# Attention layer on one core: the projection to q and k in two halves, the k half moved behind the second unit's scores and maxima

**Profiler page.** The page is one execution under the profiler, slowest core; times in us unless marked ns, Lnnn a source line. Parts: engine busy times, 40 slices in busy tenths (PEclk is TensorE's granted clock), DMA queues, the critical chain, the costliest instruction groups (busy, mean ns, idle before and its releaser), DMA issues.

```text
span 850.7 us, 19871 instructions
## 1 busy us (share of the span) xinstructions
PE 729.7 (86%) x7341; PEld 421.5 (50%) x7366; DVE 731.3 (86%) x2198; ACT 525.6 (62%) x1054; POOL 244.1 (29%) x246
## 2 busy tenths in 40 slices
PE   3755888888989888898988889998879899999998
PEld 2522554433545444355544435643435566666665
DVE  7778889999998999998899999889973777777775
ACT  2621688888667878876888787788887222222221
POOL 5510344444443545433544543200000000000000
PEclk9955799999999999999999999999999999999999
DMA  6253001123140012224000222400002011111100
GB/s 212 56 139 95 11 3 32 46 64 89 52 126 2 27 51 64 80 62 119 9 26 27 67 76 83 121 10 3 2 15 75 13 50 50 50 50 50 50 26 25
DMA packets 52667, 46.94 MB, mean 55 GB/s; under 512 B 6774, under 2 KB 46297, under 8 KB 52572
## 3 DMA queue, kind: packets, MB, share of 16 engines
q1 hardware_dynamic: 50572, 43.37, 18.0%
q10 hardware_dynamic: 2000, 2.31, 0.9%
HBM read 28.61 MB, written 16.78 MB: 53 GB/s over the span
## 4 chain that ended last, share of the span: by engine, by line
PE 42%; DVE 35%; ACT 12%; DMA 4%; issue 3%; SPq 1%; ACTq 1%; POOL 0%; DVEq 0%; POOLq 0%
DVE maxj L879 12%; DVE mfull L883 10%; PE sc L1343 9%; ACT probs L764 9%; PE mx L1488 8%; PE mx L1207 5%; PE ov L1429 5%; DVE picked L1124 4%; PE mx L1343 4%; PE sc L1259 3%; PE mx L1232 3%; DMA xin<-in_L_attn_x_dram 2%; PE sc L1254 1%; PE mx L1399 1%; DVE parts L864 1%
## 5 line engine op out<-in xcount | busy, mean ns | idle before, releaser
L764 ACT ACTIVATE probs<-sc,escale 128x512 f32<-128x512 f32 (+1 forms) x640 | 378.9, 649 | 67.5 <-PE sc L1259 57.0
L627 POOL TENSOR_TENSOR wlook<-wlook,picked 128x484 f32<-128x484 f32 x144 | 177.9, 1242 | 247.0 <-DVE picked L1124 246.5
L879 DVE CUSTOM_DVE_ANT_0 maxj<-mx,causal 128x128 bf16<-128x128 f32 (+3 forms) x512 | 219.3, 485 | 11.6 <-PE mx L1232 9.8
L883 DVE TENSOR_REDUCE mfull<-mx 128x1 f32<-128x512 f32 x256 | 162.3, 683 | 18.1 <-PE mx L1232 17.6
L1429 PE MATMUL ov<-probs,vaug 128*32 128x256 f32 (+1 forms) x2560 | 162.9, 368 | 0.0
L1232 PE MATMUL mx<-ks,qs 48*128 48x512 f16 (+3 forms) x768 | 116.7, 340 | 47.5 <-DVE mfull L883 18.8
L1259 PE MATMUL sc<-qs,ks 50*128 50x256 f16 (+1 forms) x1280 | 118.5, 263 | 29.2 <-ACT probs L764 28.5
L1429 PEld LDWEIGHTS ov<-probs,vaug 128*32 128x32 f32 x2560 | 65.7, 110 | 67.4 <-issue 41.2
L572 POOL TENSOR_TENSOR rstd<-var,minus_half 128x4 f32<-128x4 f32 (+1 forms) x12 | 15.4, 1284 | 280.4 <-DVE var L819 280.4
L1259 PEld LDWEIGHTS sc<-qs,ks 50*128 50x128 f16 x1280 | 47.4, 95 | 86.5 <-ACT probs L764 69.7
L718 ACT ACTIVATE probs<-sc,gate_scale 128x512 f32<-128x512 f32 x40 | 27.5, 687 | 81.0 <-PE mx L1343 45.6
(11 more groups left out here) (156 smaller groups left out, 1231.6 us busy)
## 6 DMA issues: line engine op xcount, KB each, us to landing
parts_scratch<-parts SPq DMA_DIRECT2D x16, 512.0 KB, 3.2
qs<-parts_scratch SPq DMA_DIRECT2D x90, 64.0 KB, 2.3
ks<-parts_scratch SPq DMA_DIRECT2D x90, 64.0 KB, 2.2
xres<-in_L_attn_x_dram SPq DMA_DIRECT2D x32, 128.0 KB, 2.2
x_scratch<-x2t SPq DMA_DIRECT2D x32, 128.0 KB, 1.7
xin<-x_scratch SPq DMA_DIRECT2D x8, 512.0 KB, 4.1
out_dram<-x2t SPq DMA_DIRECT2D x32, 128.0 KB, 1.8
xin<-in_L_attn_x_dram SPq DMA_DIRECT2D x3, 1024.0 KB, 7.2
```

The source lines that it names most:

```text
L627: nc.gpsimd.tensor_tensor(w, w, picked[:, step % 2, 0:LW], ALU.add).then_inc(picked_free, 1)
L764: nc.scalar.activation(probs[:, u % NPROBS, par * HP:(par + 1) * HP, 0:w], sc_bank(u, par)[:, :, 0:w], ACT.Exp, scale=escale[:, 0:1]).then ...
L879: last = nc.vector.tensor_tensor_reduce(out=maxj[:, k, col:col + w], in0=src, in1=causal[:, BANK - w:], scale=1.0, scalar=LEAST, op0=ALU.a ...
L883: last = nc.vector.reduce_max(mfull[:, at], src, AX_X)
```

**Old kernel.**

| | before |
|---|---|
| time, median of 3 runs | 850.34 us (850.27 to 853.0) |
| the profiled execution's own time | 852.51 us |
| its span in the trace | 850.7 us |
| TensorE matmul busy (PE) | 729.7 us, 86% |
| TensorE weight load busy (PEld) | 421.5 us, 50% |
| VectorE busy (DVE) | 731.3 us, 86% |
| ScalarE busy (ACT) | 525.6 us, 62% |
| GpSimd busy (POOL) | 244.1 us, 29% |
| chain that ended last | PE 42%, DVE 35%, ACT 12%, DMA 4% |
| projections (L1207) on that chain | 5% of the span |
| mean granted TensorE clock | 0.968 |

**Computes.**

```python
# per layer: x = x + attn(layernorm(x)); x = x + ffn(layernorm(x));   x is (4, 1024, 256) f32
qkv = x @ w_qkv + b_qkv
q, k, v = split(qkv, 3)
q, k = rmsnorm(q, q_ln_w), rmsnorm(k, k_ln_w)          # over all 256 columns
scores = einsum('bhqd,bhkd->bhqk', q, k) / sqrt(16)    # 16 heads, causal mask
out = einsum('bhqk,bhkd->bhqd', softmax(scores), v)
attn = out @ w_out + b_out
ffn = (silu(x @ lut[gate_idx].T) * (x @ lut[up_idx].T)) @ lut[down_idx].T
```

**Modification.** The projection to q and k (7 products of 512 columns: the bias and six terms) is made as two times 7 products of 256 columns, each half with a bias product and accumulation of its own: first q (columns 0 to 255), then k (256 to 511). In the bodies the q half stays at the job's place, and the k half is made after `ahead` and the fills of the period's second unit, before the weighted products. The signal to ScalarE follows the k half; the one that frees the normed rows for VectorE follows the first term of the q half. Ahead of the bodies both halves are made one after the other. The other engines' programs are not touched.

```diff
--- before.py
+++ after.py
@@ -1210,9 +1210,22 @@
                         last.then_inc(xn_free, 1)
                 last.then_inc(misc_act, 1)
 
-            def queries(t):
-                evacuated("X", t)
-                project("QK", t)
+            def queries(t, halves=(0, 1)):
+                if 0 in halves:
+                    evacuated("X", t)
+                    take("QK", t)
+                m = RING[reads["QK", t][0]]
+                terms = [(k, xh, wh) for k in range(KD) for xh, wh in ((1, 1), (1, 0), (0, 1))]
+                for half in halves:
+                    cols = slice(half * D, (half + 1) * D)
+                    nc.tensor.matmul(m[:, cols], ones[:, :], bias[:, cols], start=True, stop=False)
+                    for i, (k, xh, wh) in enumerate(terms):
+                        last = nc.tensor.matmul(m[:, cols], (xTh if xh else xTl)[:, t // TC, k, t % TC * P:(t % TC + 1) * P],
+                                                (wqh if wh else wql)[:, k, cols], start=False, stop=i == len(terms) - 1)
+                        if half == 0 and i == 0:
+                            last.then_inc(xn_free, 1)
+                if 1 in halves:
+                    last.then_inc(misc_act, 1)
 
             def transpose_qk(t):
                 m = take("T", t)
@@ -1356,7 +1369,7 @@
                     elif kind == "X":
                         transpose_rows(job[1])
                     elif kind == "QK":
-                        queries(job[1])
+                        queries(job[1], (0,))
                     elif kind == "T":
                         if job[1] == 0:
 
@@ -1441,6 +1454,9 @@
                             job_part(job)
                     ahead(2 * p + 1)
                     fills(2 * p + 1)
+                    for job in jobs[p]:
+                        if job[0] == "QK":
+                            queries(job[1], (1,))
                     weighted(2 * p)
                     for job in jobs[p]:
                         if job[0] == "N":
```

**Outcome.** New time over old: 1.0377, so slower.

The changed kernel takes 884.51 us (median of 4 runs, 879.88 to 885.53) against 851.35 us of the kernel before beside it: a ratio of 1.0377, 95% interval 1.0354 to 1.040, so 33 us slower. The predicted 862 us had the direction and about a third of the size; the range ended at 874 us.

The account below looks back on a forecast made before the run. Engines were to take turns at being last, VectorE fullest. Half of 17 us over 24 periods, 2 us for bank waits and 1.5 us for the start gave 12 us more: 862 us, range 852 to 874 us.

Parts of the forecast that it names:

- What bounds: Engines take turns at being last, VectorE fullest; ScalarE, its order unchanged, waits for all of q and k before its exponentials.
- The term for scores and maxima: The copy of q and k starts later by the second unit's scores and maxima, 0.55 us a period.
- The waits for a free bank: Where maxima wait for VectorE to free a bank (0.43 us once), the k half waits too: 2 us.
- The absorption by VectorE: VectorE's slack absorbs part of each delay in the 24 periods; only half of their 17 us was counted.
- The split's own cost: Second bias product and slow first step: about 0.15 us a period; projections of the first eight tiles add 1.5 us.
- The way to the other side: VectorE is the real limit; maxima 0.75 us sooner fill 4 of its 10 us waits: 846 us; chance of faster 0.12.

**Why the prediction had the sign right and the size wrong.**

**What bounds: right.** The prediction said that ScalarE's order stays and that it would stand before the copy of q and k until the k half is made, so that early scores find no reader. That is the main cause of the 33 us: ScalarE's idle time before these copies went from 30.9 to 65.5 us, and with ScalarE copying a table of constants, and so not waiting, in both kernels, the late k half cost 6.0 us (849.52 against 843.56 us) instead of 33, though it was made as late as in the changed kernel. The Trainium skill, "TensorE: Matmul & The Clock Gate", section "Architectural detail: the array is 16× 32×32, not 1× 128×128", calls ScalarE's queue a strict first-in, first-out one. The trace agrees: no exponential passes the waiting copy, even where the scores for it are 4 us old (made at about 286.4, read at 290.46 us).

**What lies between the halves.** In what follows, the distance between the halves of a tile is the time from the start of the last product of the q half to the start of the k half. With both halves made one behind the other it is 0.12 us, 2.9 us over the 24 tiles; in the changed kernel it is 35.1 us.

**The term for scores and maxima: too small by a third.** It was 0.55 us a tile, 13.2 us over 24 tiles. With the k half behind the second unit's scores but ahead of its maxima the distance was 0.54 to 0.71 us, 14.4 us over the tiles, which is 11.5 us more than with both halves together, and the kernel took 862.42 us, 10.7 us above the kernel before. The maxima's own products come to 8.2 us (35.1 less 14.4, less 12.5 us of waits for VectorE). Together that is 19.7 us, 0.82 us a tile. The 0.55 us was read at one tile; 9 of the 24 have four more products in their scores and stand at 0.70 to 0.71 us where the others stand at 0.54 us, and TensorE's steps into the scores (0.21 us instead of 0.12) and out of them (0.31 instead of 0.23) were not in it.

**The waits for a free bank: wrong, the term mis-sized most.** They were put at 2 us for the whole kernel; they are 12.5 us. In the kernel before, 6 of the 24 tiles have such a wait at this place, 0.38 to 0.44 us, 2.4 us in all; the 2 us are about that old sum. But the q half alone ends 0.8 us sooner than the whole projection did, so TensorE comes to that place earlier and waits longer: at a tile followed in both traces (the third of the second body) 1.17 us instead of 0.38. Those 6 waits became 1.17 to 1.24 us, and 9 more tiles wait 0.32 to 0.81 us where they had not waited. VectorE did not free the bank sooner; what was brought forward in front of it became waiting time, and the k half inherited all of it.

**The absorption by VectorE: wrong.** Half of the delay was to vanish in VectorE's slack. Next to nothing vanished: 32.2 us more distance between the halves (35.1 less 2.9) gave 33 us of time, and 11.5 us more gave 10.7 us. VectorE was 94% busy before the change (422.95 of the 450 us from 140 to 590 us), but it can't run on during the delay: its next reductions need maxima from TensorE, which come behind scores, which wait for the exponentials of the unit before, which stand behind the copy. Its idle time before reductions rose by 33.5 us, the loss seen from the other side; with ScalarE copying constants and the same late k half, VectorE's waits for maxima from 140 to 590 us were 14.9 us, against 44.3 us in the changed kernel and 15.1 us before. A high busy share told of little idle time there, not of a queue of work to live on.

**The split's own cost: wrong, and small.** The second bias product and slow first step were counted with 0.15 us a tile, 3.6 us in the bodies, and 1.5 us ahead of them. With both halves in place the kernel took 851.55 us against 851.69: nothing that can be told from the noise. The first step of a narrow projection is 0.20 us where the wide one's was 0.42 us (300.50 to 300.92 us; the prediction's 0.39 us starts from the chain's 300.53), which pays for the second.

**The sum.** The runs put 19.7 us for scores and maxima, 12.5 us for the waits and nothing for the split, with next to nothing absorbed: 32.2 us of the 33. Beside the forecast's 12 us, the waits make 10.5 us of the difference, the absorption 8.4 us, scores and maxima 6.5 us, and the split 5.1 us the other way.

**The way to the other side**, in which earlier maxima fill VectorE's waits, did not occur: from 140 to 590 us its waits for maxima were 15.1 us before (10.3 and 4.8 us, for the two kinds of reduction) and 44.3 us after (20.0 and 24.3 us).

**What to carry to other kernels.**

To move the end of a job behind other work, look first at who reads the job's result and what stands behind that reader in its own queue: here the moved half gated the next exponentials, and nearly every microsecond between the two halves was paid. A piece put behind a wait on another engine inherits that wait, and here bringing the wait forward made it longer (2.4 us became 12.5). Before counting on the slack of an engine, look whether it has work at hand that doesn't come through the delayed chain; VectorE had none to show for it here.

**What the runs showed of the hardware.**

Products of 256 columns in this f32 form follow each other every 0.12 us against 0.235 us for 512 columns, although the records of their weight loads last 0.19 us each; with twice the weight loads the kernel's time did not change (ratio 1.0004).

In the profiled execution of the changed kernel the granted clock fell to its lower level (0.50, 1.2 GHz) three times between 105 and 590 us, for 13.7 us in all, from 293.4, 344.6 and 426.5 us on; in that of the kernel before it fell twice, for 6.8 us in all, from 251.6 and 398.4 us on. The first of the three follows a wait of TensorE for the exponentials behind the copy of q and k, the other two lie elsewhere. The columns are window, its length, busy us and count of PE, PEld, DVE, ACT and POOL, then the granted clock, the DMA share and GB/s:

```profile
289.00:291.00 2.00, 0.71 (x16) 0.27 (x9) 1.07 (x4) 1.83 (x6) 0.55 (x3) 1.00 0.00 0
291.00:294.00 3.00, 2.29 (x24) 1.27 (x24) 2.10 (x10) 3.00 (x9) 1.58 (x2) 0.90 0.00 0
294.00:301.00 7.00, 7.00 (x56) 4.68 (x58) 5.33 (x20) 2.28 (x5) 1.21 (x1) 0.55 0.27 75
```

TensorE had been busy for 0.71 of 2 us from 289 to 291 us, standing 1.49 us for exponentials. Within 294 to 301 us the mean of 0.55 holds the end of the lower level at 300.3 us. The next copy came 12.1 us after the last one, where the same two copies lie 9.5 and 9.2 us apart in the first and the third body. Those bodies have the same stall (3.22 us before the copy) and no such fall, so what decides it stays open. The 2.6 to 2.9 us are part of this one profile. They don't make the loss: the run of the changed kernel with the highest granted clock, 0.971, still took 879.88 us, 28.5 us above the kernel before.
